# One Trainium2 kernel: gate and up contracted in 128 and 64 rows on two halves of the array, a token list by partition and turn, one store of the token weights, and gathers issued before the expert loads

## The chip, the cores and the metric

The kernel runs on 1 core of one Trainium2 chip. The metric is the device time of one execution in microseconds; what is given for the kernel before is the median of 3 runs. The engines are called as in the profile: PE (TensorE; PEld is its loading of weights, LDWEIGHTS), DVE (VectorE), ACT (ScalarE), POOL (GpSimd) and SP (SyncE, which here only issues DMAs). A "q" behind an engine's name means its instruction queue.

## What is computed

64 sequences of 48 tokens (16 image patches and 32 text tokens each) are embedded into 192 numbers, pass a two-way Mamba block with two layer norms, and then a mixture of experts: 8 experts, 2 per token. The output is the normed Mamba output plus the expert output. Each of the 3072 tokens has two (token, expert) pairs. Cut to the part that the change touches:

```python
D, E, H = 192, 8, 768
p1, e1, p2, e2 = top_two(softmax(x3 @ router_w.T))     # weights normed over the two
for e in (e1, e2):
    gate = silu(x3 @ Wg[e].T)                          # Wg, Wu: [E, 768, 192]
    up   = x3 @ Wu[e].T
    y   += p * ((gate * up) @ Wd[e].T)                 # Wd: [E, 192, 768]
out = h2 + y
```

## The kernel before, in words

The program has two blocks. `build_mamba` takes the tokens in 8 chunks (NCH) of 384: 128 partitions by NT = 3 turns. At the end of a chunk `sp_store` (line 761) writes the normed result `h2` to the output and its second norm `x3` to a scratch table in DRAM (`dram["x3"]`, shown in the profile as `x_scratch`), both through `rows_of` (line 771); the router's logits stay in SBUF as `logits[128, NTT, E]` with NTT = 24 turns.

`build_experts` then sorts the token pairs by expert into NJ = 55 tiles of 128 slots and works through them one by one. Everything is float32; a float32 MATMUL call leaves two LDWEIGHTS and two MATMUL records.

Routing (`dve_route`, lines 1374 to 1456) is a chain of DVE steps, each waiting for the one before. For both choices it builds `is_tile` (which tile a pair falls in), the token's number split into a high and a low part on that mask (`id_tile`, lines 1435 and 1436) and `is_row` (line 1437); 48 bfloat16 matmuls (line 1568) turn these into the list of tokens by slot, `place`. SP stores the pair weights `row_w` beside the tokens in the scratch table, one DMA per chunk (line 1483), and POOL waits for that before its first gathers.

For tile `j` with buffer `b = j % 2`:

- POOL gathers 128 scratch rows of XW = 200 numbers (192 of the token, 8 weights) into `xs` (`pool_gather`, line 1285).
- PE transposes `xs` in two halves of KH = 96 columns into `xps` (line 1291), ACT copies it to `xsT` (line 1297).
- PE computes gate and up into one PSUM tile `gu` of 1536 columns (`pe_gu`, line 1304): three pieces of 512 columns, two contractions of 96 rows each.
- ACT applies SiLU to the gate half (`act_g`, line 1310), DVE multiplies it by the up half (`hid`, line 1315).
- PE transposes `hid` (`hps`, line 1321), ACT copies it (`hidT`, line 1327), PE contracts it with `wd` (`yps`, line 1333), DVE scales by the weight (`ys`, line 1340), and POOL scatters `ys` into the output with an adding DMA (`pool_y`, line 1361).

PE's order within a tile is: gate and up of `j`, transposes of `j + 1`, down of `j - 1`, transposes of `hid` of `j`. DVE's order is: the row places `yidx` of `j + 2` (line 1345, which waits for the scatter of `j - 2`), the tile's weights, `hid` of `j`, `ys` of `j - 1`. A scatter waits until the scatter before it has landed. Tiles 0 to 5 are written out (HEAD = 6), 6 to 53 are twelve rounds of a loop over four tiles, and 54 is the last.

SP loads the 8 experts' weights (`weights(e)`: `w13`, 1152 KB, line 1475, and `wd`, 576 KB, line 1476): experts 0 and 1 at the start of the block, 2 behind the stores of `row_w`, and 3 to 7 once the first two gathers have landed. In the first six tiles PE waits at tile `j` for expert `j`.

Of the kernel before, what the change touches and what calls it, by code (L numbers as in the profile page):

```python
# [42 lines left out]
XW = D + E  # L43
# [27 lines left out]
def build_mamba(nc, a, dram, ident, logits, sem):  # L71

    with ExitStack() as ctx:
# [678 lines left out]
        def norm_x3(eng, c):  # L752
            eng.wait_ge(qa.sem, qa.after("rs3", c))
            wait(eng, x3_out, 16 * c)
# [299 lines left out]
        def _(sp):  # L1054
# [14 lines left out]
            sp.wait_ge(x3_out, 16 * NCH)  # L1069
# [86 lines left out]
def build_experts(nc, a, dram, ident, logits, sem):  # L1156


    with ExitStack() as ctx:  # L1159
# [8 lines left out]
        w13 = sb("w13", [KH, E, 2, 2 * HF])  # L1168
        wd = sb("wd", [128, E, HF // 128, D])
        dest = sb("dest", [128, NTT], I32)  # L1170
        dest_hi = sb("dest_hi", [128, NTT], I32)
        dest_lo = sb("dest_lo", [128, NTT], I32)
        hi = sb("hi", [128, NTT], BF16)
        lo = sb("lo", [128, NTT], BF16)
# [48 lines left out]
        xsT = sb("xsT", [KH, 2, 2, 128])  # L1223
# [8 lines left out]
        gu = pb("gu", [128, 2 * HF])  # L1232
# [3 lines left out]
        cnt = pb("cnt", [128, 512])  # L1236
# [5 lines left out]
        rt_p = sem("routing_counts")  # L1242
        rt_t = sem("tokens_by_slot")
        weights_out = sem("token_weights_stored")
        xs_in = [sem(f"slot_tile_loaded{b}") for b in range(2)]
        xt_ps = sem("slot_tile_transposed")
# [40 lines left out]
        def pe_xT(pe, j, b, n):  # L1287
            pe.wait_ge(xs_in[b], 16 * n)
            wait(pe, xt_sb, j)
            for k in range(2):  # L1290
                mm = pe.transpose(xps[0:KH, 128 * k:128 * k + 128], xs[:, b, KH * k:KH * k + KH], ident[:])  # L1291
            mm.then_inc(xt_ps, 1)

        def act_xT(act, j, b):
            act.wait_ge(xt_ps, j + 1)
            wait(act, gu_ok, j - 1)
            act.activation(xsT[:, b].rearrange("p k t -> p (k t)"), xps[0:KH, 0:256], ACT.Copy).then_inc(xt_sb, 1)

        def pe_gu(pe, j, b, e):
            pe.wait_ge(xt_sb, j + 1)  # L1300
            wait(pe, hid_ok, j)
            for n in range(3):
                for k in range(2):
                    mm = pe.matmul(gu[:, 512 * n:512 * n + 512], xsT[:, b, k, :], w13[:, bass.ds(e, 1), k, 512 * n:512 * n + 512].rearrange("p a n -> p (a n)"), start=(k == 0), stop=(k == 1))  # L1304
            mm.then_inc(gu_ok, 1)

        def act_gate(act, j):
            act.wait_ge(gu_ok, j + 1)
            wait(act, hid_ok, j)
            act.activation(act_g[:], gu[:, 0:HF], ACT.Silu).then_inc(sg_ok, 1)  # L1310

        def dve_hid(v, j):
            v.wait_ge(sg_ok, j + 1)
            wait(v, ht_ps, j)
            v.tensor_tensor(hid[:], act_g[:], gu[:, HF:2 * HF], ALU.mult).then_inc(hid_ok, 1)  # L1315
# [31 lines left out]
        def dve_weight(v, j, b, n):  # L1347
            v.wait_ge(xs_in[b], 16 * n + 16)
            v.tensor_tensor(own_w[:, b, :], xs[:, b, D:XW], of_tile[:, bass.ds(j, 1), :].rearrange("p a e -> p (a e)"), ALU.mult).then_inc(own_ok, 1)
# [13 lines left out]
        def owner_of(pe, j):  # L1363
# [6 lines left out]
                   "tile0 high0 low0 row0 tile1 high1 low1 row1 den w0 w1 of0 of1 row_w ge sum owner began of_tile empty token token2 place")  # L1370
# [6 lines left out]
        def dve_route(v):  # L1377
# [24 lines left out]
            v.tensor_scalar(dest_hi[:], dest[:], 6, None, ALU.arith_shift_right)  # L1402
            v.tensor_scalar(dest_lo[:], dest[:], 63, None, ALU.bitwise_and)
# [4 lines left out]
            v.tensor_scalar(hi[:], dest_hi[:], 1.0, None, ALU.add)  # L1408
            v.tensor_copy(lo[:], dest_lo[:])
            v.tensor_scalar(place[:, NJ:NJ + 1], spare_f[:], -64.0, None, ALU.add).then_inc(mk_v, 1)  # L1410
# [268 lines left out]
```

## Time and profile before

| | |
|---|---|
| median of 3 runs | 1962.69 us (1962.38 to 1964.44) |
| the profiled execution: its own time | 1964.64 us |
| its span | 1962.8 us |
| PE, DVE, POOL, ACT busy, share of the span | 80%, 71%, 55%, 44% |
| PE: gate and up (line 1304) | 299.1 us busy in 660 MATMUL records |
| PE: down (line 1333) | 116.4 us busy in 660 records |
| moved by DMA | 144.57 MB, mean 74 GB/s |

The page cuts the span into 40 slices. From the third to the 28th DVE is the busiest engine (8 or 9 tenths): that is the Mamba block, which ends at about 1437.5 us. From the 32nd to the 39th PE stands at 9 tenths and DVE at 1 or 2: these are the expert tiles. Between them lie the routing, in which hardly any engine but DVE is busy, and the first tiles. Busy shares are averages; what a change to one stage is worth is read from that stage's rows.

### The profile page before, as it was taken

Reading aid. Unit: us, or ns where it says so; the run is one execution under the profiler, and the core shown is the slowest. Engines: PE = TensorE matmul, PEld = TensorE weight load, DVE = VectorE, ACT = ScalarE, POOL = GpSimd, SP = SyncE. Lnnn points to the kernel's source line nnn. Section 1 sums busy time; section 2 is a strip of 40 time slices with the busy share of each in tenths; the row PEclk is TensorE's granted clock in tenths of the full one; section 3 lists DMA queues with packets and bytes.
Section 4 is the critical chain, followed back from the end, with each engine's and each line's share of the span. In section 5 each row is a group of like instructions: output and inputs, shape, how many; then the busy total and the mean of one; then the engine's idle time right before and its main releaser. Section 6 shows DMA issues by size and latency. Waiting matters only on the chain. (4 is left out here: it accounts for less than half of the span.)

```text
span 1962.8 us, 20242 instructions
## 1 busy us (share of the span) xinstructions
PE 1562.2 (80%) x5098; PEld 902.7 (46%) x5099; DVE 1384.7 (71%) x1552; ACT 868.8 (44%) x1944; POOL 1087.0 (55%) x635
## 2 busy tenths in 40 slices
PE   5867787896788688677868868886725999999997
PEld 3434344454445344344534434442413566666665
DVE  4499989998998998999899899989771122222221
ACT  2565545654555564465556456564301222222221
POOL 2466677676767768576775867667401233333332
PEclk8889889897998899899989989998857999999999
DMA  3412303131240413124031212312038111111111
GB/s 83 154 34 97 121 34 141 39 117 55 87 145 9 140 49 106 54 87 147 9 139 49 106 54 87 129 42 100 1 85 228 26 25 25 25 25 25 25 25 21
DMA packets 49163, 144.57 MB, mean 74 GB/s; under 512 B 13118, under 2 KB 26028, under 8 KB 48332
## 3 DMA queue, kind: packets, MB, share of 16 engines
q1 hardware_dynamic: 36956, 129.61, 19.6%
q0 software_dynamic: 12144, 14.30, 4.4%
q8 instruction: 18, 0.29, 0.1%
q14 instruction: 45, 0.37, 0.1%
HBM read 132.67 MB, written 11.21 MB: 73 GB/s over the span
## 5 line engine op out<-in xcount | busy, mean ns | idle before, releaser
L634 POOL TENSOR_TENSOR ring<-dtu,brep 128x1536 f32<-128x1536 f32 x192 | 666.6, 3474 | 377.9 <-DVE states L645 338.0
L657 PE MATMUL py<-ring,ident 128*128 128x384 f32 x1536 | 613.6, 545 | 222.6 <-ACT yg L670 141.2
L645 DVE TENSOR_TENSOR_SCAN states<-states,ring 128x768 f32<-128x768 f32 x384 | 674.3, 1756 | 91.9 <-ACT states L621 76.5
L657 PEld LDWEIGHTS py<-ring,ident 128*128 128x128 f32 x1536 | 306.6, 209 | 499.1 <-issue 155.5
L621 ACT ACTIVATE states<-dt_,aneg 128x376 f32<-128x376 f32 x768 | 405.8, 559 | 0.1
L647 DVE TENSOR_TENSOR ring<-states,crep 128x768 f32<-128x768 f32 x384 | 367.5, 957 | 13.2
L1304 PE MATMUL gu<-w,xsT 96*128 x660 | 299.1, 603 | 7.1 <-issue 6.5
L618 ACT ACTIVATE states<-zero_cols 128x16 f32<-128x16 f32 x384 | 70.0, 182 | 511.8 <-DVE ring L647 506.5
L1285 POOL DMA_INDIRECT xs<-x_scratch,yidx x56 | 55.3, 987 | 246.9 <-PE xps L1291 124.8
L1304 PEld LDWEIGHTS gu<-w,xsT 96*128 96x128 f32 x660 | 123.0, 193 | 146.0 <-issue 146.0
L1345 DVE COPY yidx<-place 128x1 int32 (+1 forms) x56 | 8.4, 153 | 253.3 <-DMA out_tokens<-ys,yidx 253.3
L1361 POOL DMA_INDIRECT out_tokens<-ys,yidx x55 | 87.3, 1587 | 127.4 <-DVE ys L1340 64.8
L1310 ACT ACTIVATE act_g<-gu 128x768 f32<-128x768 f32 x55 | 44.6, 811 | 254.5 <-PE gu L1304 254.5
L466 PE MATMUL pf<-xT,wxz 97*128 97x384 f32 (+1 forms) x384 | 144.1, 513 | 15.6 <-ACT xT L453 8.2
L489 PE MATMUL pf<-xc,tap_diag 128*128 128x384 f32 x384 | 130.6, 488 | 0.0
L1333 PE MATMUL yps<-wd,hidT 128*128 x660 | 116.4, 326 | 1.0 <-ACT hidT L1327 1.0
L1315 DVE TENSOR_TENSOR hid<-act_g,gu 128x768 f32<-128x768 f32 x55 | 52.5, 954 | 87.4 <-ACT act_g L1310 87.4
L466 PEld LDWEIGHTS pf<-xT,wxz 97*128 97x128 f32 (+1 forms) x384 | 75.5, 200 | 76.5 <-ACT xT L453 12.9
L1333 PEld LDWEIGHTS yps<-wd,hidT 128*128 128x128 f32 x660 | 105.9, 190 | 1.7 <-issue 1.7
L692 PE MATMUL pq<-w2t,yg 128*128 128x192 f32 x288 | 64.4, 383 | 45.8 <-DVE h L703 43.8
L489 PEld LDWEIGHTS pf<-xc,tap_diag 128*128 128x128 f32 x384 | 72.4, 189 | 52.9 <-issue 0.3
L1327 ACT ACTIVATE hidT<-hps 128x768 f32<-128x768 f32 x55 | 44.6, 811 | 105.5 <-PE hps L1321 105.5
(225 smaller groups left out, 1457.8 us busy)
## 6 DMA issues: line engine op xcount, KB each, us to landing
brep<-b_c_rows SPq DMA_DIRECT2D x64, 768.0 KB, 4.1
crep<-b_c_rows SPq DMA_DIRECT2D x64, 768.0 KB, 5.9
w<-in_w SPq DMA_DIRECT2D x8, 1152.0 KB, 13.8
wd<-in_wd SPq DMA_DIRECT2D x8, 576.0 KB, 14.8
ptok<-in_p_tok SPq DMA_DIRECT2D x8, 384.0 KB, 3.7
pT<-in_p_T SPq DMA_DIRECT2D x8, 384.0 KB, 5.0
out_tokens<-h SPq DMA_DIRECT2D x8, 288.0 KB, 2.1
x_scratch<-x SPq DMA_DIRECT2D x8, 288.0 KB, 2.8
```

The lines of the kernel that those rows point to most:

```text
L466: mm = pe.matmul(p[:, 0:T], wxz[0:rows, d, k, 128 * o:128 * o + 128], xT[0:rows, k].rearrange("p b l -> p (b l)"), start=(k == 0), stop=(k ...
L489: mm = pe.matmul(p[:, 0:T], tap_diag[:, o, k, :], xc[:, o, :, at:at + L], start=(k == 0), stop=(k == KC))
L618: act.activation(start, zero_cols[:].unsqueeze(2), ACT.Copy)
L621: op = act.activation(x0[:, k, :, lo:lo + L - 1], src, ACT.Exp, scale=aneg[:, o, n:n + 1])
L634: gp.tensor_tensor(ring[:, w % NRING], dtu[:, d, o, :].unsqueeze(1).to_broadcast([128, GN, T]), brep[:, ng], ALU.mult).then_inc(dbu_ok, 1)
L645: v.tensor_tensor_scan(h_in, h_in, x_in, 0.0, ALU.mult, ALU.add).then_inc(scan_ok, 1)
L647: v.tensor_tensor(x, h, half_of(crep[:, ng], i), ALU.mult).then_inc(hc_ok, 1)
L657: mm = pe.matmul(py[:, 0:T], ident[:], ring[:, w % NRING, i, :], start=(ng == 0 and i == 0), stop=False)
L692: pe.matmul(pq[:, at:at + D], yg[:, i // NC, i % NC, 128 * t:128 * t + 128], w2t[:, i % NC, :], start=(i == 0), stop=False)
L1304: mm = pe.matmul(gu[:, 512 * n:512 * n + 512], xsT[:, b, k, :], w13[:, bass.ds(e, 1), k, 512 * n:512 * n + 512].rearrange("p a n -> p (a n ...
L1333: mm = pe.matmul(yps[:, 0:D], hidT[:, b, 128 * k:128 * k + 128], wd[:, bass.ds(e, 1), k, :].rearrange("p a n -> p (a n)"), start=(k == 0), ...
L1361: gp.indirect_dma_start(dram["out"], bass.IndirectOffsetOnAxis(ap=yidx[:, r:r + 1], axis=0), ys[:, b, :], None, compute_op=ALU.add).then_i ...
```

## The change

Gate and up keep their sums but are cut otherwise. The 192 rows of the contraction are taken as 128 and 64 instead of 96 and 96. The first 128 rows are four MATMUL calls (512 and 256 columns for gate, the same for up). The last 64 rows of gate lie on partitions 0 to 63 and those of up on 64 to 127 of a tile `rest`, so that gate's calls use the upper and up's the lower half of the array, in turn. For that, columns 128 to 191 of a token are kept twice in its scratch row (now XW = 264 numbers), so that the transposed tile has them on both halves; gate and up get two PSUM banks each (`cnt` moves into `yps` to make room). `rest` isn't kept for all experts: SP loads it per tile into one of two buffers (`sp_rest`), 384 KB, when gate and up of tile `j - 2` are done.

Tokens are numbered by partition, then turn (`p * 24 + t`), so that the weights go out in one DMA and the token number is a turn (DVE) and a partition (ACT, `scale=own_p`) on the mask. The loads of expert 2 move behind the first two gathers.

```diff
-XW = D + E
+XR = 256
+XW = XR + E
...
             sp.dma_start(rows_of(rows, c), src[:]).then_inc(done, 16)
+            if what == "x3":
+                sp.dma_start(rows_of(dram["x3"][:, D:XR], c), x3[:, :, 128:D]).then_inc(x3_out, 16)
...
-            return table[0:NTOK, :].rearrange("(c p t) d -> c p t d", c=NCH, t=NT)[bass.ds(c, 1)].rearrange("a p t d -> p (a t) d")
+            return table[0:NTOK, :].rearrange("(p c t) d -> c p t d", c=NCH, t=NT)[bass.ds(c, 1)].rearrange("a p t d -> p (a t) d")
...
-        w13 = sb("w13", [KH, E, 2, 2 * HF])
+        w13 = sb("w13", [128, E, 2 * HF])
+        rest = sb("rest", [128, 2, HF])
...
-        gu = pb("gu", [128, 2 * HF])
+        gu = pb("gu", [128, 2048])
+        gate_up = [gu[:, 1024 * i:1024 * i + HF] for i in range(2)]
...
-            for k in range(2):
-                mm = pe.transpose(xps[0:KH, 128 * k:128 * k + 128], xs[:, b, KH * k:KH * k + KH], ident[:])
-            mm.then_inc(xt_ps, 1)
+            pe.transpose(xps[:, 0:128], xs[:, b, 0:128], ident[:])
+            pe.transpose(xps[:, 128:256], xs[:, b, 128:XR], ident[:]).then_inc(xt_ps, 1)
...
+        def sp_rest(sp, j, b):
+
+            wait(sp, gu_ok, j - 1)
+            if not isinstance(j, int):
+                alone(sp)
+            e = sp.value_load(owner[0:1, bass.ds(j, 1)], min_val=0, max_val=E - 1)
+            sp.dma_start(rest[:, b, :], a["w13_rest"][:, bass.ds(e, 1), :].rearrange("p a n -> p (a n)")).then_inc(rest_in[b], 16)
+
+        def pe_gu(pe, j, b, n, e):
             pe.wait_ge(xt_sb, j + 1)
             wait(pe, hid_ok, j)
-            for n in range(3):
-                for k in range(2):
-                    mm = pe.matmul(gu[:, 512 * n:512 * n + 512], xsT[:, b, k, :], w13[:, bass.ds(e, 1), k, 512 * n:512 * n + 512].rearrange("p a n -> p (a n)"), start=(k == 0), stop=(k == 1))
+            pieces = ((0, 512), (512, HF))
+            for i in range(2):
+                for lo, hi in pieces:
+                    pe.matmul(gate_up[i][:, lo:hi], xsT[:, b, 0, :], w13[:, bass.ds(e, 1), HF * i + lo:HF * i + hi].rearrange("p a n -> p (a n)"), start=True, stop=False)
+            pe.wait_ge(rest_in[b], 16 * (n + 1))
+            for lo, hi in pieces:
+                for i in range(2):
+                    rows = slice(64 * i, 64 * i + 64)
+                    mm = pe.matmul(gate_up[i][:, lo:hi], xsT[rows, b, 1, :], rest[rows, b, lo:hi], start=False, stop=True)
             mm.then_inc(gu_ok, 1)
...
-                turn(v, v.tensor_tensor(id_tile[:, k, :, 0, :], is_tile[:, k], hi[:].unsqueeze(2).to_broadcast([128, NTT, NJ]), ALU.mult), f"high{k}")
-                turn(v, v.tensor_tensor(id_tile[:, k, :, 1, :], is_tile[:, k], lo[:].unsqueeze(2).to_broadcast([128, NTT, NJ]), ALU.mult), f"low{k}")
+                turn(v, v.tensor_tensor(id_tile[:, k, :, 0, :], is_tile[:, k], turn_b[:].unsqueeze(2).to_broadcast([128, NTT, NJ]), ALU.mult), f"high{k}")
...
             weights(0)
+            sp.dma_start(rest[:, 0, :], a["w13_rest"][:, 0, :]).then_inc(rest_in[0], 16)
             weights(1)
             sp.wait_ge(rv.sem, rv.after("row_w", 0))
-            rows = dram["x3"][0:NTOK, D:XW].rearrange("(c p t) e -> c p t e", c=NCH, t=NT)
-            for c in range(NCH):
-                sp.dma_start(rows[c], row_w[:, NT * c:NT * c + NT, :]).then_inc(weights_out, 16)
-            weights(2)
+            sp.dma_start(dram["x3"][0:NTOK, XR:XW].rearrange("(p t) e -> p t e", t=NTT), row_w[:]).then_inc(weights_out, 16)
+            sp.wait_ge(rv.sem, rv.after("owner", 0))
+            sp_rest(sp, 1, 1)
             for b in range(2):
                 sp.wait_ge(xs_in[b], 16)
-            for e in range(3, E):
+            for e in range(2, E):
                 weights(e)
+            for j in range(2, HEAD):
+                sp_rest(sp, j, j % 2)
+            with sp.Fori(0, (NJ - HEAD - 1) // 4) as i:
+                for r in range(4):
+                    sp_rest(sp, 4 * i + HEAD + r, r % 2)
+            sp_rest(sp, LAST, LAST % 2)
...
-            gp.wait_ge(weights_out, 16 * NCH)
+            gp.wait_ge(weights_out, 16)
...
+            for k in range(2):
+                act.wait_ge(rv.sem, rv.after(f"tile{k}", 0))
+                act.activation(id_tile[:, k, :, 1, :], is_tile[:, k], ACT.Copy, scale=own_p[:]).then_inc(rt_l, 1)
...
             for k in range(2):
+                pe.wait_ge(rt_l, k + 1)
                 pe.wait_ge(rv.sem, rv.after(f"row{k}", 0))
```

The diff leaves out the names and setup steps that follow from the new numbering, the host's laying out of `w13` and `w13_rest`, and the reordering of the output on the host.

What PE is given for one of the first tiles (the numbers behind a name are columns of the result or rows by columns; `ISA` sets an address). Before:

```order
L1304 ISA [waits hidden_ready,slot_tile_ready]
L1304 MATMUL gu<-w,xsT 128x512
...
L1291 MATMUL xps<-ident,xs 96x128 [waits slot_tile_ready,slot_tile_loaded0]
L1291 MATMUL xps<-ident,xs 96x128
L1365 TENSOR_LOAD owner
L1365 ISA x2
```

and with the change:

```order
L1318 ISA [waits hidden_ready,slot_tile_ready]
L1318 MATMUL gu<-w,xsT 128x512
L1318 ISA
L1318 MATMUL gu<-w,xsT 128x256
...
L1323 MATMUL gu<-rest,xsT 128x512 [waits rest_weights_loaded1]
L1323 MATMUL gu<-rest,xsT 128x512
L1323 MATMUL gu<-rest,xsT 128x256 x2
L1296 MATMUL xps<-ident,xs 128x128 [waits slot_tile_ready,slot_tile_loaded0]
L1297 MATMUL xps<-ident,xs 128x128
L1384 TENSOR_LOAD owner
```

Six calls of 512 columns (the row with its ISA stands six times) have become two of 512 and two of 256 over all rows (the pair of rows stands once for gate and once for up), and behind a new wait two of 512 and two of 256 on half the rows, gate and up in turn.

What SP is given between the stores of `row_w` and the loads of the later experts (`w` and `wd` are one expert's weights). Before:

```order
L1483 DMA x_scratch<-row_w 384x1x8 [waits routing_dve]
L1483 DMA x_scratch<-row_w 384x1x8 x7
L1475 DMA w<-in_w 96x3072
L1476 DMA wd<-in_wd 128x1152
L1475 DMA w<-in_w 96x3072 [waits slot_tile_loaded1,slot_tile_loaded0]
```

and with the change:

```order
L1498 DMA x_scratch<-row_w 3072x1x8 [waits routing_dve]
L1309 TENSOR_LOAD owner [waits routing_dve]
L1309 ISA x2
L1310 ISA
L1310 DMA rest<-in_w_rest 128x768
L1491 DMA w<-in_w 128x1536 [waits slot_tile_loaded1,slot_tile_loaded0]
L1492 DMA wd<-in_wd 128x1152
...
L1309 TENSOR_LOAD owner [waits gate_up_done]
L1309 ISA x2
L1310 ISA
L1310 DMA rest<-in_w_rest 128x768
```

Eight stores have become one, the load of `rest` for tile 1 stands ahead of the wait for the gathers, six experts' loads behind it instead of five, and the load of `rest` for tile 2 behind all of them in the same queue.

## Rows read from the trace of the kernel before

**Rows 1.** The page: chain of work that ended last, by engine.

```profile
PE 22%; DVE 2%; DMA 1%; issue 1%; SPq 0%; ACT 0%; POOLq 0%; POOL 0%; DVEq 0%
```

**Rows 2.** That chain in order of time, tiles of the loop: start us, us, what.

```profile
1696.52 5.15 PE gu L1304 x12
...
1704.50 5.15 PE gu L1304 x12
...
1713.05 5.41 PE gu L1304 x12
```

**Rows 3.** The same chain from the first gather to tile 4.

```profile
1476.74 8.02 DMA xs<-x_scratch,yidx
...
1486.08 8.12 PE gu L1304 x12
...
1505.88 12.47 DMA out_tokens<-ys,yidx
...
1521.26 7.40 PE gu L1304 x12
...
1531.49 5.34 PE gu L1304 x12
```

**Rows 4.** Timeline of PE, end of the Mamba block: start us, us, instruction (rows*columns).

```profile
1414.64 2.22 PE L692 MATMUL pq<-w2t,yg 128*128 128x192 f32 x12 [2.00 <-POOL yg L681]
1416.79 0.59 PE L693 MATMUL pq<-dtw,ones 1*128 1x192 f32 x2
1417.30 1.89 PE L692 MATMUL pq<-w2t,yg 128*128 128x192 f32 x10
```

**Rows 5.** Timeline of DVE and SP, end of the Mamba block and routing.

```profile
1428.71 0.34 SPq L769 DMA_DIRECT2D out_tokens<-h  x1
...
1454.81 1.53 DVE L1436 TENSOR_TENSOR id_tile<-is_tile,lo 128x1320 bf16<-128x1320 bf16 x1
1456.38 3.36 DVE L1437 TENSOR_TENSOR is_row<-col,at_row_b 128x3072 bf16<-128x3072 bf16 x1
...
1469.81 5.24 SPq L1483 DMA_DIRECT2D x_scratch<-row_w  x8
```

**Rows 6.** Timeline of POOL, the second gather.

```profile
1478.12 0.95 POOL L1285 DMA_INDIRECT xs<-x_scratch,yidx  x1 [0.31 <-issue]
```

**Rows 7.** Expert 3's second load, issued at 1485.39: KB, us to landing.

```profile
wd<-in_wd SPq DMA_DIRECT2D x1, 576.0 KB, 9.3
```

**Rows 8.** Expert 7's second load, issued at 1489.48: KB, us to landing.

```profile
wd<-in_wd SPq DMA_DIRECT2D x1, 576.0 KB, 32.8
```

**Rows 9.** All 56 gathers of `xs`: us from issue to landing.

```profile
DMA to landing us min/median/max: 2.6/2.7/9.1
```

**Rows 10.** All 55 scatters of `ys`: us from issue to landing.

```profile
DMA to landing us min/median/max: 3.4/3.6/12.5
```

**Rows 11.** Windows at the restart in tile 3: busy per engine, PEclk, DMA share, GB/s.

```profile
1521.00:1525.00 4.00, 4.00 (x7) 1.74 (x6) 0.39 (x3) 0.81 (x1) 1.54 (x1) 0.50 0.35 55
...
1526.00:1530.00 4.00, 4.00 (x17) 2.50 (x16) 0.46 (x1) 1.08 (x2) 0.78 (x1) 1.00 0.10 26
```

**Rows 12.** Timeline of DVE, POOL and ACT, one tile of the loop.

```profile
1703.89 0.42 DVE L1340 TENSOR_SCALAR ys<-yps,yweight 128x192 f32<-128x192 f32 x1 [0.38 <-PE yps L1333]
1705.32 1.59 POOL L1361 DMA_INDIRECT out_tokens<-ys,yidx  x1 [1.91 <-issue]
1709.02 0.15 DVE L1345 COPY yidx<-place 128x1 int32 x1 [4.72 <-DMA out_tokens<-ys,yidx]
1709.37 0.16 DVE L1351 TENSOR_REDUCE yweight<-own_w 128x1 f32<-128x8 f32 x1
1709.69 0.81 ACT L1310 ACTIVATE act_g<-gu 128x768 f32<-128x768 f32 x1 [4.34 <-PE gu L1304]
1710.54 0.95 DVE L1315 TENSOR_TENSOR hid<-act_g,gu 128x768 f32<-128x768 f32 x1 [1.01 <-ACT act_g L1310]
```

More of the change, by code:

```diff
@@ L753, in norm_x3 @@
             eng.wait_ge(qa.sem, qa.after("rs3", c))
-            wait(eng, x3_out, 16 * c)
+            wait(eng, x3_out, 32 * c)
             wait(eng, qfull, QJ * (c - 1) + 4)
@@ L1068, in _ @@
             sp.wait_ge(h2_out, 16 * NCH)
-            sp.wait_ge(x3_out, 16 * NCH)
+            sp.wait_ge(x3_out, 32 * NCH)
             sp.wait_ge(filled, 32)
@@ L1166, in pb @@
             return ctx.enter_context(nc.psum_tensor(name, shape, dt))
-        w13 = sb("w13", [KH, E, 2, 2 * HF])
+        w13 = sb("w13", [128, E, 2 * HF])
+        rest = sb("rest", [128, 2, HF])
         wd = sb("wd", [128, E, HF // 128, D])
[L1170 to L1174, printed above, removed]
+        turn_i = sb("turn_i", [128, NTT], I32)
+        turn_b = sb("turn_b", [128, NTT], BF16)
+        own_i = sb("own_i", [128, 1], I32)
+        own_p = sb("own_p", [128, 1])
         col_i = sb("col_i", [128, 128], I32)
@@ L1222, in build_experts @@
         xs = sb("xs", [128, 2, XW])
-        xsT = sb("xsT", [KH, 2, 2, 128])
+        xsT = sb("xsT", [128, 2, 2, 128])
         act_g = sb("act_g", [128, HF])
@@ L1235, in build_experts @@
         yps = pb("yps", [128, 512])
-        cnt = pb("cnt", [128, 512])
+        cnt = yps
         w_in = [sem(f"expert{e}_loaded") for e in range(E)]
@@ L1242, in build_experts @@
         rt_p = sem("routing_counts")
+        rt_l = sem("routing_rows")
         rt_t = sem("tokens_by_slot")
@@ L1245, in build_experts @@
         xs_in = [sem(f"slot_tile_loaded{b}") for b in range(2)]
+        rest_in = [sem(f"rest_weights_loaded{b}") for b in range(2)]
         xt_ps = sem("slot_tile_transposed")
@@ L1309, in act_gate @@
             wait(act, hid_ok, j)
-            act.activation(act_g[:], gu[:, 0:HF], ACT.Silu).then_inc(sg_ok, 1)
+            act.activation(act_g[:], gate_up[0], ACT.Silu).then_inc(sg_ok, 1)
         def dve_hid(v, j):
@@ L1314, in dve_hid @@
             wait(v, ht_ps, j)
-            v.tensor_tensor(hid[:], act_g[:], gu[:, HF:2 * HF], ALU.mult).then_inc(hid_ok, 1)
+            v.tensor_tensor(hid[:], act_g[:], gate_up[1], ALU.mult).then_inc(hid_ok, 1)
         def pe_hT(pe, j):
@@ L1369, in build_experts @@
                    "totals cum tiles0 tiles1 tiles2 ends starts excl off map s slots slot in_tile at_row in_tile_b at_row_b "
-                   "tile0 high0 low0 row0 tile1 high1 low1 row1 den w0 w1 of0 of1 row_w ge sum owner began of_tile empty token token2 place")
+                   "tile0 high0 row0 tile1 high1 row1 den w0 w1 of0 of1 row_w ge sum owner began of_tile empty token token2 place")
         def turn(v, op, name):
@@ L1401, in dve_route @@
             v.tensor_copy(spare_f[:], spare_i[:])
-            v.tensor_scalar(dest_hi[:], dest[:], 6, None, ALU.arith_shift_right)
-            v.tensor_scalar(dest_lo[:], dest[:], 63, None, ALU.bitwise_and)
+            v.tensor_copy(turn_b[:], turn_i[:])
+            v.tensor_copy(own_p[:], own_i[:])
             v.memset(one8[:], 1.0)
@@ L1407, in dve_route @@
             v.memset(carry_on[:, :, 0:1], 0.0)
-            v.tensor_scalar(hi[:], dest_hi[:], 1.0, None, ALU.add)
-            v.tensor_copy(lo[:], dest_lo[:])
-            v.tensor_scalar(place[:, NJ:NJ + 1], spare_f[:], -64.0, None, ALU.add).then_inc(mk_v, 1)
+            v.tensor_scalar(place[:, NJ:NJ + 1], spare_f[:], -1.0, None, ALU.add).then_inc(mk_v, 1)
             v.wait_ge(mk_v, 3)
@@ L1497, in _ @@
             gp.iota(col_i[:], pattern=[[1, 128]], base=0, channel_multiplier=0)
[L1498 to L1499 removed]
+            gp.iota(spare_i[:], pattern=[[0, 1]], base=NTOK + 1, channel_multiplier=1)
+            gp.iota(turn_i[:], pattern=[[1, NTT]], base=1, channel_multiplier=0)
+            gp.iota(own_i[:], pattern=[[0, 1]], base=0, channel_multiplier=1)
             gp.memset(every[:], 1.0).then_inc(mk, 1)
```

22 lines of the change are left out of this document (10 added, 12 removed).

## The prediction

> **What bounds the kernel now.** I read the page's chain first: by engine PE carries 22% of the span and everything else 6% [rows 1]. The reader should see that this chain reaches back only to the routing; the Mamba block ahead of it is DVE's. So I asked for the same chain in order of time inside the expert stage: one tile after the other is gate and up, 5.15 us of 12 records, and the next one starts 7.98 us after it [rows 2]. The other 2.83 us (transposes, down) are PE too; the fourth tile of a round, after a branch, takes 8.55. With 55 tiles PE's own work sets the end, and 12 records of 512 columns at 0.429 us are the largest part. The start of the stage is different: the first gather takes 8.02 us, gate and up of tile 0 8.12, and a scatter of 12.47 us stands in the chain before tile 3 [rows 3]. Last I read the DMA landings there and the DVE and POOL rows of one tile of the loop, to see which wait is next once PE is shorter.
>
> The sum is made against the profiled execution, 1964.64 us, which is 1.95 above the median; I take 1.95 off at the end. Two runs of this kernel can be told apart from about 0.2%, 4 us.
>
> **Gate and up, the rows of 128.** Two calls of 512 and two of 256 columns, two records each: 4 x 0.429 + 4 x 0.215 = 2.58 us. Before, 5.15.
>
> **Changing between 128 rows and 64.** No row shows a 64-row matmul. The nearest shows 2 records of one row between two sets of 12 with 128 rows [rows 4]: from the first start to the next set's first start 2.66 us, while 14 records at 0.1625 (1.95 / 12 of the down matmuls, also 192 columns) would be 2.28. One change there and back costs 0.39 us. Bounds 0 and 0.39; I take 0.39 since that set, too, leaves the full height of the array and returns.
>
> **Gate and up, the rows of 64.** Eight records: 4 of 512 columns, 4 of 256. This decides the case and no row shows two matmuls at once, so both ends are open: nothing overlaps, 4 x 0.429 + 4 x 0.215 = 2.58 us; or gate's and up's always do, 1.29. What the rows do show is that records start in program order and that one call leaves two records with a weight load each [rows 2, 4]. In program order a call's second record stands ahead of the other half's first. It needs the same half, so it waits for the first record; the other half's first starts beside it only then. Per pair that is three record lengths instead of four, and between the pairs one length is shared: 3 x 0.429 + 2 x 0.215 = 1.72 us. I take this.
>
> Gate and up then take 2.58 + 1.72 + 0.39 = 4.69 us: **0.46 less per tile**, a period of 7.52.
>
> **What must keep up.** `rest` for tile `j` is asked for when gate and up of `j - 2` end and needed 2.8 + 7.5 + 2.8 = 13 us later; 384 KB at the rate below are 1.5 us, so nothing. A scatter cycle stands behind PE [rows 12]: `ys` ends at 1704.31, its scatter is issued at 1705.32, lands, `yidx` follows at 1709.02, the weight ends at 1709.53, then `hid` (0.95) and the next `ys` (0.42) can run: 4.71 + 0.55 + 0.95 + 0.46 = 6.67 us per tile. That is under 7.52, so it costs nothing yet. The transposes of 128 instead of 96 columns stream the same 128 columns: nothing. The wider gather rows are 1056 bytes for 800: nothing, they are covered by most of a tile.
>
> **Mamba block.** A second store per chunk behind the `x3` store, on SP's queue. One SP issue is 0.34 us [rows 5]; SP waits for other engines there and the last one lands before the router ends. Nothing.
>
> **Routing.** DVE loses the `lo` step twice: 2 x 1.57 [rows 5] = 3.14 us on the chain. ACT takes it; by `act_g` (0.81 for 768 elements [rows 12]) 1320 elements are about 1.4 us, under the next two DVE steps. The store: 8 issues of 384 rows take 5.24 us, one of 128 rows takes 0.34 [rows 5]. One issue of 3072 rows lies between 0.66 (an eighth of 5.24) and 5.24; a straight line through 128 and 384 rows gives 3.7, which I take. The store starts at 1466.7, and the first gather, 1.69 us after the issue as before, at 1472.1 instead of 1476.74 [rows 3].
>
> **Gathers ahead of the loads.** The first gather took 8.02 us beside expert 2's load [rows 3]; alone it takes the median of 2.7 [rows 9]. Gate and up of tile 0 start at 1472.1 + 2.7 + 1.3 = 1476.1: **10 us earlier**.
>
> **Where those 10 us go.** SP's queue lands in order: expert 3's second load at 1485.39 + 9.3 = 1494.7 [rows 7], expert 7's at 1489.48 + 32.8 = 1522.3 [rows 8]. Four experts of 1.77 MB in 27.6 us are 256 GB/s. `rest` of tile 2 now stands behind six experts of 1.38 MB, issued when the second gather (1.38 us behind the first [rows 6]) has landed, 1476.1. They need 8.26 MB / 256 = 32.3 us, plus 2.8 until the stream runs (expert 3 took 9.7 in all, 6.9 of it transfer), plus 1.5 for `rest`: it lands at 1512.6. Tiles 0 and 1 are done by about 1491; PE then stands still in tile 2 for some 19 us. Before, PE restarted after the long scatter (landed 1518.35 [rows 3], then `hid`) at about 1519.7, and the granted clock stood at 0.50 (1.2 of 2.4 GHz) until it rose between 1525 and 1526 [rows 11]: some 5.6 us. I take the same here. From the restart to tile 3 lie 1.72 + 0.20 + 2.83 = 4.75 us of full-clock work, of which 5.6 us do 2.8, so tile 3 starts at 1512.6 + 5.6 + 1.95 = 1520.1 and tile 4 at 1527.7. Before, tile 4 started at 1531.49 [rows 3]: **3.8 us** are left. The long scatter no longer counts, since it lands inside this wait.
>
> **The sum.** 3.8 + 51 tiles (4 to 54) x 0.465 = 3.8 + 23.7 = 27.5. 1964.64 - 27.5 = 1937.1, less 1.95: **1935 us**, 1.4% faster. Its own range: with no cost of changing 1915, with a weight load (some 0.12 us) exposed in each record pair 1943.
>
> **Rivals.**
>
> *The halves overlap fully.* Then 1.29 instead of 1.72, a period of 7.08, 0.90 per tile, 4.7 at the start: 50.6 less, **1912 us**. For it: gate and up use other rows and other PSUM banks. Against it: the two records per call in program order. The Trainium skill, "TensorE: Matmul & The Clock Gate", Part 3 (packing small matmuls), gives a pack of row tiles the time of one matmul plus some 4 ns per tile, which is this case; the same part says that matmuls start and end in program order, which is the forecast. No run here shows either.
>
> *The halves don't overlap at all,* so that the change doesn't do what it says. Gate and up are 2.58 + 2.58 + 0.39 = 5.55, 0.39 more than before: 19.9 over 51 tiles, against 2.1 gained at the start: **1980 us, slower**. For it: in every stretch that I read records follow one another at their full length. Against it: none of them had two row groups free.
>
> *The scatter takes PE's place, slower.* POOL's scatter of 3.6 us [rows 10] now shares the DMA engines with 384 KB of `rest` per tile, 1.5 us of transfer. Each us that a scatter lands later lengthens the cycle of 6.67 by one; from 1.31 us on it exceeds the old 7.98. With the whole 1.5 it is 8.2: 51 x 0.22 = 11 more, less 3.8, **1970 us**. For it: beside the experts' loads a scatter took 12.5 and a gather 9.1 [rows 9, 10]. Against it: `rest` starts with the end of gate and up, and by the rows the scatter's issue starts 3.7 us after that (1705.32 against 1696.52 + 5.15) and takes 1.59; `rest` should be almost over.
>
> **How the numbers follow.** Forecast 0.47, full overlap 0.18, none 0.20, scatter 0.10, the rest (two small effects that cancel) 0.05. Faster are the first two, and half of the scatter's case, where it takes back a part only: 0.70. Same: 0.05. Slower: 0.25. The range leaves out the case without overlap: from 1905, under full overlap with the changes for less, to 1972, over the scatter's bound.
>
> **What would show it.** In the changed kernel's timeline the `rest` matmuls of gate and up should overlap in starts: from the first to the transposes 1.9 us (forecast), 1.5 or 2.8. Tiles should be 7.5 apart. DVE's wait for the scatter before `yidx` should shrink by as much as the tile. In tile 2 PE should wait some 19 us for `rest`, at about 1493 to 1512. The first gather should land in under 3 us. Wrong is the forecast if tiles stand 8.2 apart or more, or if `hid` waits for `yweight` and not for `act_g`.

## The result, and the profile after

The changed kernel takes **1895.87 us** (median of 4 runs, 1895.66 to 1897.79) where the kernel before takes 1962.63 beside it: ratio 0.966, 95% interval 0.9643 to 0.9677. That is 3.4% faster, where 1935 was forecast, and below the range given (1905 to 1972). The profiled execution took 1895.89 us with a span of 1893.7.

By engine the chain looks as it did [rows 1]:

```profile
PE 20%; DVE 1%; DMA 1%; issue 0%; POOLq 0%; ACT 0%; POOL 0%; SPq 0%; DVEq 0%
```

In order of time, tiles of the loop (start us, us, what), against [rows 2]:

```profile
1693.31 2.58 PE gu L1318 x8
1695.89 1.49 PE gu L1323 x8
1697.38 0.26 PE xps L1296
1697.64 0.11 PE xps L1297
1697.75 1.95 PE yps L1352 x12
1699.71 0.66 PE hps L1340 x6
...
1708.08 2.58 PE gu L1318 x8
...
1715.14 2.58 PE gu L1318 x8
```

Two neighbours stand 7.06 apart (1708.08 to 1715.14; 7.05 by the first records), where it was 7.98. The 128 rows take the forecast 2.58; the 64 rows take 1.49, everything included. Eight records one after the other would be 2.58.

From `row_w` to tile 4, against [rows 3]:

```profile
1464.91 4.25 DMA x_scratch<-row_w
...
1469.76 2.84 DMA xs<-x_scratch,yidx
...
1473.95 5.48 PE gu L1318 x8
...
1481.69 17.93 DMA rest<-in_w_rest
...
1499.67 2.93 PE gu L1323 x8
...
1505.94 2.58 PE gu L1318 x8
...
1512.99 2.64 PE gu L1318 x8
```

Tile 0 starts 12.1 us earlier than before, tile 4 18.5 us earlier (1512.99 against 1531.49). The wait for tile 2's `rest`, which the forecast put here, is here, but it ends at 1499.62 (1481.69 + 17.93) and not at 1512.6. PE's row in the timeline gives its length:

```profile
1490.88 2.79 PE L1318 MATMUL gu<-w,xsT 128*128 x8
1499.67 2.93 PE L1323 MATMUL gu<-rest,xsT 64*128 64x512 f32 x8 [6.00 <-DMA rest<-in_w_rest]
```

6.00 us idle, not 19, and then eight records that take twice their 1.49 us. The windows there (columns as in [rows 11]) show why: the clock is granted at 0.50, which is 1.2 of 2.4 GHz, until some time after 1503.

```profile
1502.00:1503.00 1.00, 1.00 (x6) 0.47 (x3) 0.00 (x0) 0.35 (x1) 0.00 (x0) 0.50 0.44 127
1503.00:1504.00 1.00, 1.00 (x8) 1.00 (x7) 0.51 (x1) 0.73 (x2) 0.00 (x0) 0.84 0.03 8
```

**Where 69.1 us of span went** (1962.8 less 1893.7): 18.6 by the first record of tile 4 (1512.82 for 1531.42); 49.4 from there to the start of tile 54 (361.0 us, where it was 410.4); 1.1 behind that. Of the 18.6, 1.8 are no effect of the change: the Mamba block ends at another moment in each execution, and its logits ended at 1435.9 here and at 1437.7 in the execution before.

### The profile page after: what moved, and what is told of

Read it like the earlier page. It is cut to its first block and busy times, and to the rows that moved or that the text cites. A ratio compares the mean times of both kernels' runs of the same rounds, so it can differ in the third digit from the quotient of the medians.

```text
span 1893.7 us, 21043 instructions
## 1 busy us (share of the span) xinstructions
PE 1500.1 (79%) x5318; PEld 888.2 (47%) x5319; DVE 1382.1 (73%) x1548; ACT 871.8 (46%) x1946; POOL 1086.9 (57%) x636
## 5 line engine op out<-in xcount | busy, mean ns | idle before, releaser
L1318 PE MATMUL gu<-w,xsT 128*128 x440 | 155.2, 496 | 5.5 <-issue 4.9
L1318 PEld LDWEIGHTS gu<-w,xsT 128*128 128x128 f32 x440 | 80.3, 193 | 65.8 <-issue 62.8
L1323 PE MATMUL gu<-rest,xsT 64*128 64x256 f32 (+1 forms) x440 | 87.2, 515 | 6.0 <-DMA rest<-in_w_rest 6.0
```

Of the source, the lines that this page charges most:

```text
L1318: pe.matmul(gate_up[i][:, lo:hi], xsT[:, b, 0, :], w13[:, bass.ds(e, 1), HF * i + lo:HF * i + hi].rearrange("p a n -> p (a n)"), start=Tru ...
L1323: mm = pe.matmul(gate_up[i][:, lo:hi], xsT[rows, b, 1, :], rest[rows, b, lo:hi], start=False, stop=True)
```

## The experiments

Where an edit is to the changed kernel, compare with 1895.87. The kernel before took 1962.4 to 1962.9 beside each of them. Runs are given with their ratio to it and its interval where there was one. Over all profiled executions of this document the logits end between 1435.7 and 1438.0 us, whatever the edit behind them, and everything behind them shifts by as much; where the start of the tiles is compared, it is therefore also counted from the end of the logits (to the first record of tile 4: 93.8 us before, 77.0 in the changed kernel), one execution each.

**One half of the array** (`one_half`): gate's and up's last 64 rows both on partitions 0 to 63, so that nothing can run side by side.

```diff
-        rest = sb("rest", [128, 2, HF])
+        rest = sb("rest", [64, 2, 2 * HF])
...
-                    rows = slice(64 * i, 64 * i + 64)
-                    mm = pe.matmul(gate_up[i][:, lo:hi], xsT[rows, b, 1, :], rest[rows, b, lo:hi], start=False, stop=True)
+                    mm = pe.matmul(gate_up[i][:, lo:hi], xsT[0:64, b, 1, :], rest[:, b, HF * i + lo:HF * i + hi], start=False, stop=True)
```

> The changed kernel with gate's and up's last 64 rows both on partitions 0 to 63, so that both use the same half of the array; sums, calls, columns and bytes per tile stay. If the gain of the tiles comes from the two halves working at once, the rest matmuls of a tile take 1.28 us more (2.78 instead of 1.49 from the first to the transposes), tiles stand 8.3 us apart instead of 7.05, and the time is 1895.9 + 55 x 1.28 = 1966 us, slower than the kernel before. If the gain came from the new shapes or the loads alone, it stays near 1896.

1969.46 us (1967.18 to 1970.31), ratio 1.0032 (1.0019 to 1.0045): the whole gain is gone and 0.3% more. Its chain in the loop:

```profile
1691.71 2.58 PE gu L1318 x8
1694.30 2.77 PE gu L1322 x8
...
1700.05 2.58 PE gu L1318 x8
```

The same eight records take 2.77 us instead of 1.49, and the tile 8.34 instead of 7.05. These two rows also part the two terms that could not be read before: 2.58 for the records themselves plus 0.19 for going over to 64 rows; and 1.49 less the same 0.19 is 1.30, half of 2.58. So the halves overlap completely.

**Gate's two calls, then up's** (`gate_then_up`): the order of the last four calls alone.

```diff
-            for lo, hi in pieces:
-                for i in range(2):
+            for i in range(2):
+                for lo, hi in pieces:
```

> The changed kernel with the rest matmuls in another order: gate 512, gate 256, up 512, up 256, instead of gate and up in turn. If PE lets a record of the free half start whatever stands ahead of it in program order, up's first record starts with gate's first and nothing changes (1896 us). If it looks ahead only past the second record of the same call, up starts when gate's last call is reached: four records of gate cost 1.28 us, of which up's first 512 columns overlap with about one quarter; tiles some 0.9 us longer, 1945 us.

1898.54 us (1897.32 to 1899.11), ratio 0.9673 (0.9658 to 0.9688), and in the loop:

```profile
1694.57 2.58 PE gu L1318 x8
1697.15 1.50 PE gu L1323 x8
```

1.50 for 1.49: all four of gate's records now stand ahead of up's first, and nothing is lost in a tile. The trace shows the records in pairs, 13 ns apart (7 ns in the changed kernel), each pair one record length behind the last. The first pair, by the timeline of PE from 1697.05 to 1697.10:

```profile
1697.09 0.71 PE L1323 MATMUL gu<-rest,xsT 64*128 64x512 f32 x2
```

The trace names both halves' records alike, but it gives their columns: the four pairs have 512, 512, 256 and 256. Gate beside up gives just that; with the two records of one call side by side, in program order, it would be 512, 256, 512, 256. This is the assumption of the forecast, put to the test and refuted: a record isn't held back by one that is ahead of it in the program and waits for the other half.

**Expert 2's loads ahead of the gathers again** (`load_first`).

```diff
+            weights(2)
             sp.wait_ge(rv.sem, rv.after("owner", 0))
...
-            for e in range(2, E):
+            for e in range(3, E):
```

> The changed kernel with expert 2's loads where they stood before, ahead of the first two gathers. If the gathers' place is worth what I gave it, the first gather takes 6 to 8 us instead of 2.84 and the time is 3 to 5 us longer, 1900 us. The rival: the end of the first stretch is set by the rest load of tile 2, which stands behind all experts' loads; these then start 5 us earlier and are over earlier, so the time stays within 3 us of 1895.9 or falls.

1893.76 us (1892.55 to 1895.22), ratio 0.9649 (0.9636 to 0.9662). The interval overlaps the changed kernel's, so no gain is claimed; what is clear is that undoing this part costs nothing. The chain and PE's row in tile 2:

```profile
1470.65 5.30 DMA xs<-x_scratch,yidx
...
1477.31 4.24 PE gu L1318 x8
...
1503.30 2.63 PE gu L1318 x8
```

```profile
1498.76 1.56 PE L1323 MATMUL gu<-rest,xsT 64*128 64x512 f32 x8 [3.00 <-DMA rest<-in_w_rest]
```

The first gather takes 5.30 instead of 2.84 and tile 0 starts 3.4 us later; but PE then waits 3.00 instead of 6.00 for `rest`, the records behind the wait take 1.56 instead of 2.93, so the clock is not lost, and tile 3 starts 2.6 us *earlier*. The granted clock there is 1.00 (2.4 GHz):

```profile
1498.00:1500.00 2.00, 1.24 (x8) 0.69 (x8) 0.05 (x1) 0.00 (x0) 0.00 (x0) 1.00 0.08 16
```

"Gathers ahead of the loads" only moved the wait.

**Eight stores of `row_w`** (`eight_stores`), three turns each, in the new token order.

```diff
-            sp.dma_start(dram["x3"][0:NTOK, XR:XW].rearrange("(p t) e -> p t e", t=NTT), row_w[:]).then_inc(weights_out, 16)
+            rows = dram["x3"][0:NTOK, XR:XW].rearrange("(p t) e -> p t e", t=NTT)
+            for c in range(NCH):
+                sp.dma_start(rows[:, NT * c:NT * c + NT, :], row_w[:, NT * c:NT * c + NT, :]).then_inc(weights_out, 16)
```

> The changed kernel with the token weights stored in eight DMAs of 384 rows again. One issue now takes 0.65 us, so seven more cost 4.6 us before the first gather; the loads of experts 2 to 7 and the rest load of tile 2 come as much later: 1900.5 us. The rival, that the issue is hidden behind the routing's end (the row places are ready some 3.9 us after the store starts), gives 2 us: 1897.5.

1898.63 us (1897.14 to 1901.4), ratio 0.9675 (0.9662 to 0.9688). The chain there:

```profile
1465.63 0.37 DVE row_w L1461
1469.64 1.97 DMA x_scratch<-row_w
1471.87 3.47 DMA xs<-x_scratch,yidx
```

The gather is issued 5.87 us after the end of `row_w` (1466.00), against 4.88 (1464.88 to 1469.76) with one store: 1.0 us by the trace. By tile 4 it is 2.4 us, counted from the logits (79.4 for 77.0): the gather takes 3.47 for 2.84, `rest` of tile 2 lands 1.5 us later, and PE stays at half clock longer behind it (its 12 records of `yps` take 2.99 for 2.07). The 2.8 us between the medians agree with that, but the two intervals overlap. The one store is issued in far less than the forecast 3.7 us, but its data take longer:

```profile
1464.91 0.65 SPq L1498 DMA_DIRECT2D x_scratch<-row_w  x1
```

0.65 us of issue and 4.25 to landing, against the last of the eight, issued 3.6 us later and landed in 1.97.

**The `low` half on DVE again** (`low_on_dve`).

```diff
+                turn(v, v.tensor_tensor(id_tile[:, k, :, 1, :], is_tile[:, k], own_b[:].unsqueeze(2).to_broadcast([128, NTT, NJ]), ALU.mult), f"low{k}")
...
-                act.activation(id_tile[:, k, :, 1, :], is_tile[:, k], ACT.Copy, scale=own_p[:]).then_inc(rt_l, 1)
```

> The changed kernel with the second half of the token table (is_tile times the partition) made by DVE behind the first half, as in the kernel before, in place of ACT. Theory 1 (ACT's 1.40 us copies lie wholly beside DVE's work): the chain of the routing gets back two steps of DVE of about 1.57 us, row_w ends some 3.1 us later, and the time is 1898.5 to 1899.5. Theory 2 (the start of the tile loop waits for loads anyway, not for the routing): nothing, within 0.7 us of the changed kernel.

1899.3 us (1898.03 to 1901.84), ratio 0.9683 (0.9668 to 0.9699). The end of the routing in the chain:

```profile
1468.80 0.37 DVE row_w L1462
```

It ends at 1469.17, which is 4.3 us later than in the changed kernel; 1.1 of them come from a Mamba block that ended later in this execution (1437.0 for 1435.9), so some 3.1 are the edit's. Tile 4 starts 80.4 us behind the logits instead of 77.0, and the medians differ by 3.4 us. The two intervals overlap by a little (0.9668 to 0.9677), so it is the trace that shows that what the routing saves isn't swallowed by the waits behind it.

**The rest halves between the experts' loads** (`rest_between`), and **four buffers for them** (`rest_four`): two ways against the wait in tile 2.

```diff
-            for e in range(2, E):
-                weights(e)
-            for j in range(2, HEAD):
+            weights(2)
+            weights(3)
+            for j in range(2, HEAD - 1):
                 sp_rest(sp, j, j % 2)
+                weights(j + 2)
+            weights(HEAD + 1)
+            sp_rest(sp, HEAD - 1, (HEAD - 1) % 2)
```

> The changed kernel with SP's order in the first tiles altered: the rest loads of tiles 2 to 5 stand between the experts' loads (2, 3, rest 2, 4, rest 3, 5, rest 4, 6, 7, rest 5) instead of behind them. If PE's wait of 6.0 us in tile 2 and the half clock after it come from the place in the queue, both go: rest of tile 2 lands at about 1486, 6.0 us of wait and 2.2 us of half clock less, some 8 us, 1888 us. The rival: the scatter of tile 0, 7.7 us beside the loads, lands at 1499.4 and holds up the next hidden rows instead, and only 2 to 4 us are left, 1893 us.

1893.63 us (1892.01 to 1895.02), ratio 0.9649 (0.9635 to 0.9662). The wait in tile 2 is gone, tile 3 starts at 1500.1, 5.7 us earlier, but tile 4 at 1510.9, only 1.9 earlier. The chain between them:

```profile
1492.32 5.51 DMA out_tokens<-ys,yidx
...
1499.12 6.52 DMA xs<-x_scratch,yidx
...
1506.53 3.44 PE yps L1352 x12
...
1511.08 2.58 PE gu L1318 x8
```

The first scatter, then the gather behind it, land slowly beside the loads (5.51 and 6.52 us; the medians in the changed kernel are 3.5 and 3.3), and PE comes back at half clock (3.44 for 1.95). The new wait takes the old one's place. In the changed kernel, too, the scatter of tile 0 landed just ahead of `rest` (`yidx` behind it starts at 1499.46, the `rest` records at 1499.67), so removing the one wait uncovers the other.

For `rest_four` the core of the edit is:

```diff
-        rest = sb("rest", [128, 2, HF])
+        rest = sb("rest", [128, 4, HF])
...
-            wait(sp, gu_ok, j - 1)
+            wait(sp, gu_ok, j - 3)
...
-            sp_rest(sp, 1, 1)
+            for j in range(1, 4):
+                sp_rest(sp, j, j)
```

> The changed kernel with four buffers for rest instead of two, so that the loads for tiles 1, 2 and 3 stand ahead of the experts' loads and each later one is asked for two tiles earlier. Start as in rest_between, with the experts' loads 2.4 us later (two more rest loads ahead): 1888 us if the queue's place is the cause, 1893 if the scatter takes over. In the loop no change is expected, since rest lands 3.2 us after its issue and is needed 13 us later; if the loop were bound by rest, it would get faster.

1895.28 us (1892.28 to 1897.05), ratio 0.9656 (0.9642 to 0.967): no difference that the times show. Tile 3 starts at 1504.25, behind a scatter of 7.89 us in the chain.

**Both small edits together** (`first_between`): `load_first` and `rest_between` in one kernel.

```diff
+            weights(2)
             sp.wait_ge(rv.sem, rv.after("owner", 0))
             sp_rest(sp, 1, 1)
...
-            for e in range(2, E):
-                weights(e)
-            for j in range(2, HEAD):
+            weights(3)
+            for j in range(2, HEAD - 1):
                 sp_rest(sp, j, j % 2)
+                weights(j + 2)
...
```

> The changed kernel with expert 2's weights issued ahead of the first gathers (as in the run that did this alone) and the rest halves of tiles 2 to 5 issued between the experts' loads (as in the run that did that alone). If the two small gains of 2 us add up, the time is 1891 to 1892; if the second only takes the place of the first, because tile 4 then waits for its rest or its scatter anyway, it is 1893 to 1895.

1894.61 us (1893.34 to 1895.36, 5 runs), ratio 0.9656 (0.9642 to 0.967). They don't add: its chain, too, goes through a scatter of 5.00 and a gather of 6.58. By its times none of these four variants of the start can be told from the changed kernel. Counted from the logits, tile 4 starts at 73.5 us in `load_first`, 74.4 in `rest_between`, 75.8 in `rest_four` and 75.2 in `first_between`, against 77.0: 1.2 to 3.5 us earlier in one execution each, and again the two edits together give no more than each alone.

**Why the loads run faster.** The forecast took 256 GB/s from the kernel before. In the stretch of loads the DMA engines are full in both kernels (the last two columns are their share and GB/s); before:

```profile
1490.00:1495.00 5.00, 4.41 (x10) 1.63 (x8) 0.00 (x0) 0.78 (x2) 0.00 (x0) 0.85 1.07 288
1505.00:1510.00 5.00, 5.00 (x14) 2.25 (x13) 0.00 (x0) 0.81 (x1) 1.63 (x1) 1.00 1.07 288
```

and changed:

```profile
1480.00:1485.00 5.00, 3.45 (x20) 1.91 (x17) 1.25 (x4) 1.90 (x3) 0.94 (x1) 1.00 1.02 421
1485.00:1490.00 5.00, 5.00 (x27) 3.36 (x26) 0.95 (x1) 1.09 (x2) 0.00 (x0) 1.00 1.03 413
```

Equally busy, 1.45 times the bytes. An expert's first load changed in three ways: rows of 6144 bytes for 12288, another spacing in DRAM, and 128 partitions for 96 (and so 768 KB in all for 1152). Each was tried alone in the kernel *before*: the rows cut in two (`w_in_two`), the experts laid out one behind the other in DRAM (`w_apart`), and 128 partitions by repeating a third of the table (`w_padded`; 1536 KB per load instead of 1152, and the matmuls read the same 96).

```diff
-                sp.dma_start(w13[:, e].rearrange("p k n -> p (k n)"), a["w13"][:, e, :]).then_inc(w_in[e], 16)
+                for k in range(2):
+                    sp.dma_start(w13[:, e, k, :], a["w13"][:, e, 2 * HF * k:2 * HF * k + 2 * HF]).then_inc(w_in[e], 16)
```

> The kernel before with each expert's gate and up weights loaded in two DMAs of 6144-byte rows instead of one of 12288-byte rows; 96 partitions and the spacing of the rows in DRAM stay. The changed kernel moved experts at some 400 GB/s where the kernel before reached 250. If the length of the rows is the cause, a 6144-byte packet takes 235 ns instead of half of 799 and the loads of experts 3 to 7 end some 12 us earlier; if not, nothing changes beyond the extra issues.

```diff
-                sp.dma_start(w13[:, e].rearrange("p k n -> p (k n)"), a["w13"][:, e, :]).then_inc(w_in[e], 16)
+                sp.dma_start(w13[:, e].rearrange("p k n -> p (k n)"), a["w13"][e]).then_inc(w_in[e], 16)
```

> The kernel before with the gate and up weights laid out in DRAM expert by expert, so that the 96 rows of an expert lie end to end (12288 bytes apart) instead of 98304 apart; row length and partitions stay. If the spacing is the cause of the slow loads, the packets get faster, to about 470 ns for 12288 bytes, and the loads end some 12 us earlier; if not, they stay at about 799 ns.

```diff
-        w13 = sb("w13", [KH, E, 2, 2 * HF])
+        w13 = sb("w13", [128, E, 2, 2 * HF])
...
-reshape(KH, E, 4 * HF),
+reshape(KH, E, 4 * HF)[np.arange(128) % KH],
```

> The kernel before, with the table of the gate's and up's weights repeated up to 128 partitions, so that each expert's first load writes 128 rows of 12288 bytes (1536 KB) instead of 96 (1152 KB); the matmuls still read 96 partitions. Theory 1 (in these loads 96 rows are what is slow: 12288-byte packets took 799 ns there, which is 15 bytes a ns, and 6144-byte packets in two loads of 96 rows 374 ns, which is 16, while the 128-row loads of the change ran at 26): the packets fall to some 470 to 500 ns, the stretch of loads moves 380 to 420 GB/s, and though 2.3 MB more are moved the loads end earlier, tile 3 starts before 1515 (kernel before: 1521.3) and the time is 1948 to 1957. Theory 2 (it is the length of the row, or the two buffers' layout, and not the number of rows): the rate stays at 250 to 290 GB/s, the loads of experts 2 to 7 last 9 us longer, and the time is 1964 to 1972.

1958.81 us (one run), 1963.87 (one run), and 1956.93 (1955.97 to 1959.97, 10 runs; ratio 0.9976, interval 0.9967 to 0.9985). Windows of the three in that order:

```profile
1490.00:1495.00 5.00, 3.29 (x14) 1.55 (x13) 1.25 (x4) 1.16 (x3) 0.00 (x0) 1.00 1.03 295
```

```profile
1490.00:1495.00 5.00, 4.17 (x10) 1.61 (x8) 0.17 (x1) 1.01 (x2) 0.00 (x0) 0.87 1.01 291
```

```profile
1485.00:1490.00 5.00, 4.91 (x12) 2.07 (x10) 0.00 (x0) 0.28 (x1) 0.00 (x0) 0.88 1.04 433
1490.00:1495.00 5.00, 3.41 (x10) 1.87 (x11) 1.25 (x4) 1.61 (x3) 0.94 (x1) 0.81 1.01 425
```

Of the three only the number of partitions gives the rate of the changed kernel. From the first load of expert 3 to the landing of the last expert it is 37.3 us in the kernel before, 35.1 with the rows cut, 36.2 with the experts apart, and 30.1 with 128 partitions, though these move a fifth more bytes. The same 12288-byte packet took 803 ns in the kernel before and 462 in `w_padded` (medians from 1470 to 1525 us), and the kernel got 5.4 us faster by loading numbers that nobody reads. (Of the 4 us of `w_in_two`, 2 are a Mamba block that ended earlier: logits at 1435.7 for 1437.7. Its packets of 6144 bytes took 376 ns, against 235 on 128 partitions in the changed kernel.) The Trainium skill, "DMA: Bandwidth & Descriptors", rules for kernel authors, asks for 128 partitions, and 1 MiB or more per DMA, where bandwidth is wanted. On the partitions these traces agree (288 against 413 to 433 GB/s); the size made no difference between loads of 768 KB (changed kernel) and 1536 KB (`w_padded`). How the time with 96 partitions comes about inside the DMA engines no run here shows.

**Without the 64 rows** (`no_rest`): the matmuls on `rest` left out, its loads and waits kept (PE now waits for `rest` between gate's and up's calls).

```diff
-                    pe.matmul(gate_up[i][:, lo:hi], xsT[:, b, 0, :], w13[:, bass.ds(e, 1), HF * i + lo:HF * i + hi].rearrange("p a n -> p (a n)"), start=True, stop=False)
-            pe.wait_ge(rest_in[b], 16 * (n + 1))
-            for lo, hi in pieces:
-                for i in range(2):
-                    rows = slice(64 * i, 64 * i + 64)
-                    mm = pe.matmul(gate_up[i][:, lo:hi], xsT[rows, b, 1, :], rest[rows, b, lo:hi], start=False, stop=True)
+                    mm = pe.matmul(gate_up[i][:, lo:hi], xsT[:, b, 0, :], w13[:, bass.ds(e, 1), HF * i + lo:HF * i + hi].rearrange("p a n -> p (a n)"), start=True, stop=True)
```

> The changed kernel without the eight matmuls of 64 rows in each tile: the last 64 of the 192 rows of the contraction are left out (the rest loads, the waits and all else stay). Theory 1 (PE alone sets the period of 7.05 us): each tile falls by the 1.49 us from the end of the 128-row part to the next transposes, to 5.56, and the time falls by 51 x 1.49 = 76 us, to 1818 to 1822. Theory 2 (the scatter's cycle, hid to ys to scatter to yidx to hid, is almost as long: in the loop ys waits only 0.52 us for PE, and hid starts 0.03 us after act_g's end): the period falls to some 6.5 us only, and the time to 1862 to 1872.

1861.75 us (one run), at the edge of the second theory and 40 us above the first. Its chain is no longer PE's:

```profile
1664.80 3.57 DMA out_tokens<-ys,yidx
...
1668.51 0.10 DVE yidx L1361
...
1669.84 0.43 POOL xs L1291
...
1671.16 3.54 DMA out_tokens<-ys,yidx
...
1677.62 3.62 DMA out_tokens<-ys,yidx
```

Scatter to scatter 6.36 and 6.46 us: the scatter lands, `yidx` follows, POOL issues the gather with it and only then the next scatter. Of 1.49 us taken from PE some 0.65 per tile reach the end (34 us in all). This is the next bound, and it stands right behind PE in the changed kernel.

## Why the prediction was wrong, point by point

- **What was right**: PE's gate and up set the period, the two halves work side by side, the change is faster, and a new wait for `rest` stands in tile 2. The time is outside the range because of two terms; with either of them right, the forecast would have come out at some 1914 or 1922, inside it.
- **The step that failed first: "the rows of 64", 1.72 us.** It rested on "in program order a call's second record stands ahead of the other half's first", so that the other half's record starts only beside the second one. No row showed that. Measured: 1.30, half of 2.58, with `gate_then_up` showing that even two whole calls ahead do not hold the other half. 0.42 us per tile are 51 x 0.42 = 21 of the 39 us between 1935 and 1895.9. The Trainium skill, "TensorE: Matmul & The Clock Gate", Part 3 (packing small matmuls), gives both sides: a pack of row tiles takes the time of one matmul plus some 4 ns per tile, and matmuls start and end in program order. The first is what the runs show, with 7 ns in the place of 4; the second does not hold here between two halves. The full-overlap rival named the mechanism, a period of 7.08 (measured 7.05) and 0.90 per tile, but its 1912 shares the second error.
- **The second: the load rate, 256 GB/s carried over to other loads.** It was measured on loads of 96 partitions and applied to loads of 128, which the change's own rows in the order (`w<-in_w 128x1536`) showed. Measured 413 to 421. From the first of these loads to the landing of `rest` it took 25.7 us (1473.93 to 1499.62) instead of 36.6; the wait shrank from 19 us to 6.00, and the half-clock stretch from 5.6 to some 3.6 (from 1499.67 to about 1503.3). With tile 0 2.1 us earlier than forecast (1473.95 for 1476.1; about 1.8 of it is the Mamba block that ended earlier in this execution) that makes tile 4 start 14.7 us before the forecast 1527.7.
- The sum closes over the two profiled executions: 27.5 forecast, 14.7 more at the start, 26.9 more in the tiles, 69.1 in all. Of the 26.9, 21 are the 64 rows, 2.5 the smaller cost of changing, 2.0 the loop's fourth tile and its branch (0.67 us extra where it was 0.84, twelve times), 1.0 a stall of before near tile 7; 0.4 stay open. (14.7 and 26.9 are 41.6 and not 39 mainly because the profiled execution before lay 1.95 us above its median.)
- **Changing between 128 and 64 rows, 0.39**: close. 0.19 going over (`one_half`), and the three parts that follow take 2.98 us, where they took 2.83, so some 0.15 coming back. 0.34 in all.
- **A weight load exposed in each record pair**, the forecast's own upper end of 1943: not seen, the pairs follow one another at a record's length. The sum was wrong, too: 0.12 us two or four times per tile are 12 or 24 us over 51 tiles, 1947 or 1959.
- **Mamba block, nothing**: right. With the second store the logits end between 1435.9 and 1438.0 us in ten kernels, without it between 1435.7 and 1437.7 in four.
- **Routing, -3.14 us**: right. The end of `row_w` stands 29.0 us behind the logits instead of 32.1, and `low_on_dve` puts it back. ACT's copies took 1.40 us each, as estimated.
- **The store, one issue of 3.7 us**: mis-sized, with little effect. (The straight line through the two points that it names gives 4.0.) 0.65 of issue and 4.25 of landing; the first gather starts 4.88 behind `row_w` where 5.5 was forecast and 6.96 measured before.
- **The gather alone, 2.7 us**: 2.84. But of the "10 us earlier" at tile 0 the part that comes from the place of the gathers, 3.4 us in `load_first`, was worth nothing in the end; the forecast said that most of it is lost, and why.
- **No overlap at all, 1980, slower**: `one_half` is that case, and it is slower, but by 0.3% only: its tiles 4 to 53 cost 14.4 us more (424.8 for 410.4), but its tile 4 starts 9.8 us earlier (1521.62 for 1531.42), where 2.1 were forecast; the faster loads help it as well.
- **The scatter in PE's place**: not yet. Scatters land as before (median 3.5 us for 3.6), and the slowest in 7.7 for 12.5, against [rows 10]:

```profile
DMA to landing us min/median/max: 3.4/3.5/7.7
```

  But the cycle, forecast 6.67 from [rows 12], is 6.4 in `no_rest`, 0.65 under the period, and it runs over POOL's issue of the gather and not, as forecast, over `hid` and `ys`. The rows of one tile in the changed kernel:

```profile
1697.43 0.81 ACT L1329 ACTIVATE act_g<-gu 128x768 f32<-128x768 f32 x1 [3.27 <-PE gu L1323]
1697.83 0.15 DVE L1364 COPY yidx<-place 128x1 int32 x1 [4.72 <-DMA out_tokens<-ys,yidx]
1698.17 0.16 DVE L1370 TENSOR_REDUCE yweight<-own_w 128x1 f32<-128x8 f32 x1
1698.27 0.95 DVE L1334 TENSOR_TENSOR hid<-act_g,gu 128x768 f32<-128x768 f32 x1
```

  `hid` starts 0.03 us behind the end of `act_g` (1697.43 + 0.81) and right behind `yweight`: both are on time to the same tenth. The forecast's sign "DVE's wait before `yidx` shrinks by as much as the tile" was wrong: it still reads 4.72, because it runs from the end of `ys` to the landing of that tile's own scatter, however long the tile is. What shrank is DVE's wait before `hid`: 1.01 us in [rows 12], none here.

## What to carry to other kernels

When a term decides the case and no row shows it, carry both ends to the finished time and let the range hold both. Here the range did hold full overlap, but only by 7 us (1905 for 1912), and the second error, which came in unseen, took the time out of it. A rate read from a trace belongs to the shape that it was read from: before carrying it over, put the old and the new transfer side by side (partitions, bytes per row, bytes in all). And before expecting the next edit's full worth, take the work out altogether, as `no_rest` does: it shows within one run how far the next bound is.

## What was not expected of the hardware

- Loads of 96 partitions (beside those of `wd`) run at 233 to 307 GB/s and of 128 at 387 to 433 in windows of 5 us that they fill, at the same busy share of the DMA engines (0.93 to 1.08); padding 96 to 128 made the kernel before 5.4 us faster. One load of 384 KB to 64 partitions took 4.5 us to landing (`one_half`, median; rows of 6144 bytes), to 128 partitions 3.2 (rows of 3072).
- Two float32 matmuls on 64 rows each run side by side from 7 ns apart, also where all of one half's records stand ahead of the other's in the program.
- A wait of 6.00 us cost PE its clock and one of 3.00 us did not: the granted clock behind it was 0.50 in the changed kernel and 1.00 in `load_first`, and the records there took 2.93 and 1.56 us.
